# Post and route of a graph layer with a mixture of experts: two stages merged into one that works in groups of seven tiles, and rows gathered by the experts

### Which function is being tuned?

```python
def _L0_gnn_ref(x_normed, ...):
    enh = node_features + 0.1 * query_emb
    Q, K, V = enh @ Wq + bq, ...            # (N, 4, 64)
    scores = einsum(Q[dst], K[src] + 0.2 * rel_w[relation]) / 8
    w = segment softmax of scores over dst
    agg = segment_sum(w * V[src], dst)
    msgs = where(deg > 0, agg, V)
    x = msgs @ Wo + bo + node_features
    return (x - mean) / sqrt(var + 1e-05) * gamma + beta
def _L0_ffn_ref(xt, ...):
    top_p, top_idx = top_k(softmax(xt @ Wr + br), 2)
    xn = (xt - mean) * rsqrt(var + 1e-05)
    h = gelu((xn * ln_g[e] + ln_b[e]) @ W1[e] + b1[e])
    y = h @ W2[e] + b2[e]
    return sum over the two experts of weight * y
x = x + _L0_gnn_ref(_layernorm(x), ...)
x = x + _L0_ffn_ref(_layernorm(x)[None], ...)[0]
```

### What does the change do?

Nodes now writes a table `x1v` (normalised x with bias, and V in the heads' order) and a table `xb` (x plus beta) to HBM, and no longer clears `xs`. Post and route become one stage, unrolled in 71 rounds. Per-tile scalars are handled for groups of seven tiles (the last two groups have four and three): the inverse roots by ScalarE's Ln and Exp, the choice of experts and the ranks by VectorE and TensorE. Each expert has a region of fixed size in a table `slots`; for each node and choice GpSimd scatters 8 bytes into it, the node's number and its weight. The normalised rows go to a table `xn` in node order. Weights of six experts are loaded during this stage, two at the start of the experts. In the experts a block's 128 slots are loaded first, and GpSimd gathers the block's rows from `xn` by an indirect transfer, three blocks ahead, in one program with the adds.

```diff
-XW = D + 2
+SLOTS = -(-(E * NPAD + MT * P) // 512) * 512
+LINE = 2
...
+                sp.wait_ge(xo_ok, t.n + 1)
+                sp.dma_start(rows(a["x1v"], t.n * P, P)[:, 0:D], xo[t.slot][:, 0, :]).then_inc(xo_out[t.slot], 16)
+                sp.dma_start(rows(a["xb"], t.n * P, P), xo[t.slot][:, 1, :]).then_inc(xo_out[t.slot], 16)
                 sp.wait_ge(kv_ok, t.n + 1)
                 sp.dma_start(rows(a["kvtab"], t.n * P, P), kv[t.slot][:]).then_inc(kv_out[t.slot], 16)
+                for w in range(WPT):
+                    sp.dma_start(rows(a["x1v"], t.n * P, P)[:, D + w * HD:D + (w + 1) * HD].rearrange("(h n) d -> n h d", n=WIN),
+                                 kv[t.slot][w * WIN:(w + 1) * WIN, D:ROW].rearrange("n (h d) -> n h d", h=HEADS)).then_inc(kv_out[t.slot], 16)
...
+                pool.tensor_tensor(xo[b][:, 0, :], x1s[b][:], g.bo[:], ALU.add).then_inc(x1b_ok, 1)
+                pool.tensor_tensor(xo[b][:, 1, :], xin[b][:], g.beta[:], ALU.add).then_inc(xo_ok, 1)
...
+SIZES = (7, 7, 7, 7, 7, 7, 4, 3)
+GROUPS = len(SIZES)
+FIRST = tuple(sum(SIZES[:i]) for i in range(GROUPS))
+LAST = tuple(f + n - 1 for f, n in zip(FIRST, SIZES))
+GMAX = max(SIZES)
+Y_LAG = 2
...
+MIX_AT = turns_after(lambda i: LAST[i] + Y_LAG + 2)
+TURN_AT = turns_after(lambda i: MIX_AT[LAST[i]] + 3)
+CHOOSE_AT = tuple(TURN_AT[LAST[i]] + 2 for i in range(GROUPS))
+PLACE_AT = tuple(c + 1 for c in CHOOSE_AT)
+ROUNDS = PLACE_AT[-1] + 1
...
+            def fix_of(n):
+                i, j = group_of(n), slot_in(n)
+                v.wait_ge(x1v_in[n % X1], 16 * (n // X1 + 1))
+                v.wait_ge(msg_ok, n + 1)
+                v.copy_predicated(msg[n % 3][:], none[i % 2][:, j, :, None].to_broadcast([P, WPT, HD]),
+                                  x1v[n % X1][:, D:2 * D].rearrange("p (w d) -> p w d", w=WPT)).then_inc(fix_ok, 1)
+
+            def y_of(n):
+                i, j = group_of(n), slot_in(n)
+                if i >= 3:
+                    v.wait_ge(xn_ok, FIRST[i - 3] + j + 1)
+                    v.wait_ge(x2_out[i % 3], 16 * (i // 3))
+                v.wait_ge(po_ok, n + 1)
+                v.tensor_tensor(y[i % 3][:, j, :], po[n % 2], x1v[n % X1][:, 0:D], ALU.add).then_inc(y_ok, 1)
...
+            def yg_of(n):
+                i, j = group_of(n), slot_in(n)
+                v.wait_ge(mv1_ok, n + 1)
+                v.scalar_tensor_tensor(out=y[i % 3][:, j, :], in0=y[i % 3][:, j, :], scalar=mv1[:, n, 0:1], in1=g.gamma[:],
+                                       op0=ALU.subtract, op1=ALU.mult).then_inc(yg_ok, 1)
+
+            def x2_of(n):
+                i, j = group_of(n), slot_in(n)
+                v.wait_ge(rs1_ok, i + 1)
+                v.wait_ge(xb_in[i % 2], 16 * (i // 2 + 1))
+                v.wait_ge(yg_ok, n + 1)
+                v.scalar_tensor_tensor(out=y[i % 3][:, j, :], in0=y[i % 3][:, j, :], scalar=rs1[:, n:n + 1], in1=xb[i % 2][:, j, :],
+                                       op0=ALU.mult, op1=ALU.add).then_inc(x2_ok, 1)
...
+            def choose(i):
+                n, p, at = SIZES[i], i % 2, span(i)
+                wide = lambda ap: ap[:, 0:n, None].to_broadcast([P, n, E])
+                each = lambda ap: ap[:, None, :].to_broadcast([P, n, E])
+                v.wait_ge(pl_ok, LAST[i] + 1)
+                v.wait_ge(sd3_ok, i + 1)
+                v.tensor_tensor(lg[:, 0:n, :], pl[:, 0:n, :], sd3[:, at, None].to_broadcast([P, n, E]), ALU.mult).then_inc(lg_ok, 1)
+                v.wait_ge(lg_ok, i + 1)
+                link(v.tensor_tensor(lg[:, 0:n, :], lg[:, 0:n, :], each(g.br), ALU.add))
+                link(v.tensor_reduce(top1[:, 0:n], lg[:, 0:n, :], AX.X, ALU.max))
...
+                v.tensor_tensor(both[p][:, 0:n, :], h1[p][:, 0:n, :], h2[p][:, 0:n, :], ALU.add).then_inc(both_ok, 1)
+                v.wait_ge(both_ok, i + 1)
+                link(v.tensor_reduce(more[:], both[p][:, 0:n, :].rearrange("p t e -> p e t"), AX.X, ALU.add))
+                wait(v, pin_ok, i)
+                v.tensor_tensor(ran[1 - p][:], ran[p][:], more[:], ALU.add).then_inc(ran_ok, 1)
+
+            def place(i):
+                n, p, at = SIZES[i], i % 2, span(i)
+                v.wait_ge(ex_ok, i + 1)
+                link(v.tensor_scalar(ex1[:, at], ex[:, at], 1.0, None, ALU.add))
+                link(v.reciprocal(line[:, at, 0, 1], ex1[:, at]))
+                link(v.tensor_tensor(line[:, at, 1, 1], ex[:, at], line[:, at, 0, 1], ALU.mult))
+                v.wait_ge(pin_ok, i + 1)
+                v.tensor_tensor(off[:, 0:n, :], pin[:, 0:n * E].rearrange("p (t e) -> p t e", e=E),
+                                ecap[:, None, :].to_broadcast([P, n, E]), ALU.add).then_inc(off_ok, 1)
+                v.wait_ge(off_ok, i + 1)
+                for k, h in enumerate((h1, h2)):
+                    link(v.tensor_tensor(sel[:, 0:n, :], h[p][:, 0:n, :], off[:, 0:n, :], ALU.mult))
+                    link(v.tensor_reduce(posf[:, 0:n, k], sel[:, 0:n, :], AX.X, ALU.add))
+                v.tensor_copy(pos[:, at, :], posf[:, 0:n, :]).then_inc(place_ok, 1)
...
+            for r in range(ROUNDS):
+                if r < NT:
+                    msg_of(r)
+                if 0 <= r - Y_LAG - 1 < NT:
+                    stats1_of(r - Y_LAG - 1)
+                for n in due(MIX_AT, r):
+                    yg_of(n)
+                if r < NT:
+                    fix_of(r)
+                if 0 <= r - Y_LAG - 1 < NT:
+                    mv1_of(r - Y_LAG - 1)
+                for n in due(MIX_AT, r - 1):
+                    stats2_of(n)
+                for n in due(MIX_AT, r):
+                    x2_of(n)
+                if 0 <= r - Y_LAG < NT:
+                    y_of(r - Y_LAG)
+                for n in due(MIX_AT, r - 1):
+                    mv2_of(n)
+                for i in range(GROUPS):
+                    if i and r == FIRST[i] - 1:
+                        dens(i)
+                    if r == MIX_AT[LAST[i]] + 2:
+                        scales(i)
+                    if r == CHOOSE_AT[i]:
+                        choose(i)
+                    if r == PLACE_AT[i]:
+                        place(i)
...
+            for i in range(GROUPS):
+                pool.wait_ge(place_ok, i + 1)
+                for n in range(FIRST[i], LAST[i] + 1):
+                    for k in two:
+                        pool.indirect_dma_start(out=a["slots"], out_offset=bass.IndirectOffsetOnAxis(ap=pos[:, n, k:k + 1], axis=0),
+                                                in_=line[:, n, k, :], in_offset=None).then_inc(placed, 16)
+            pool.wait_ge(placed, 32 * NT)
...
+            def rs1_of(i):
+                act.wait_ge(consts, 3)
+                act.wait_ge(mv1_ok, LAST[i] + 1)
+                act.activation(l1[:, span(i)], mv1[:, span(i), 1], ACT.Ln, bias=g.eps[:, 0:1]).then_inc(l1_ok, 1)
+                act.wait_ge(l1_ok, i + 1)
+                act.activation(rs1[:, span(i)], l1[:, span(i)], ACT.Exp, scale=-0.5).then_inc(rs1_ok, 1)
...
+            def xn_of(n):
+                i, j = group_of(n), slot_in(n)
+                act.wait_ge(nms_ok, i + 1)
+                if i >= 2 and j == 0:
+                    act.wait_ge(xn_out[i % 2], 16 * (i // 2))
+                    act.wait_ge(px_ok, LAST[i - 2] + 1)
+                act.activation(xn[i % 2][:, j, :], y[i % 3][:, j, :], ACT.Identity, bias=nms[:, n:n + 1], scale=sx[:, n:n + 1]).then_inc(xn_ok, 1)
...
+                if r % 7 == 4 and r // 7 < E - 2:
+                    load_w(act, a, g, r // 7)
...
+                at = sp.value_load(g.first[0:1, bass.ds(t.n, 1)], min_val=0, max_val=SLOTS - P)
+                wait(sp, to_ok, t.n - 3)
+                sp.sem_inc(sp_seen, 1)
+                wait(sp, y_ok, t.n - (YS - 1))
+                sp.sem_inc(sp_seen, 1)
+                sp.dma_start(line[t.slot][:], rows(a["slots"], at, P)).then_inc(line_in[t.slot % 4], 16)
...
+            def gather(t):
+                wait(pool, px_ok, t.n - 3)
+                pool.sem_inc(y_seen, 1)
+                pool.wait_ge(to_ok, t.n + 1)
+                pool.sem_inc(y_seen, 1)
+                pool.indirect_dma_start(out=xs[t.slot % 4][:], out_offset=None, in_=a["xn"],
+                                        in_offset=bass.IndirectOffsetOnAxis(ap=to[t.slot][:, 0:1], axis=0)).then_inc(x_in[t.slot % 4], 16)
+
+            for n in range(3):
+                gather(Step(0, n, YS))
...
-            walk(pool, 0, MT - 1, add, period=YS)
+            def body(t):
+                gather(t + 3)
+                add(t)
+            walk(pool, 0, MT - 4, body, period=YS)
+            for n in range(MT - 3, MT):
+                add(Step(0, n, YS))
...
             def y_of(t):
-                b, x = t.slot, t.slot % 4
+                b = t.slot
                 e = expert(t)
                 v.wait_ge(py_ok, t.n + 1)
                 v.tensor_tensor(yb[t.par][:], py[:], b2[:, bass.ds(e * D, D)], ALU.add).then_inc(yb_ok, 1)
```

(228 more changed lines are left out.)

575 lines of the change are left out of this document (175 added, 400 removed).

### What did one profiled run look like?

How to read it: one execution, slowest core, us unless ns; L and a number is a source line. 1 busy time by engine, 2 the same in 40 slices (tenths; PEclk the granted TensorE clock), 3 DMA queues, 4 the chain that set the end, 5 groups by cost and what they waited for, 6 DMA issues and landing times. The chain is left out here.

```text
span 2714.1 us, 81557 instructions
## 1 busy us (share of the span) xinstructions
PE 2104.3 (78%) x23306; PEld 1705.2 (63%) x23307; DVE 1681.6 (62%) x5353; ACT 1145.1 (42%) x4423; POOL 1513.0 (56%) x1504
## 2 busy tenths in 40 slices
PE   2886777777777777777778588700499999999997
PEld 1554556565656556565656466500499999999997
DVE  5442788888888888888888699843233333333332
ACT  0553555555555555555555344400133333333332
POOL 2223777777777777777776577657233333333332
PEclk9997999999999999999999555555699999999999
DMA  4877999999999999999998444382122222222222
GB/s 123 255 253 233 290 301 300 300 300 299 299 300 299 300 298 301 299 298 301 299 299 273 97 108 102 85 314 103 56 39 36 38 38 36 38 38 36 38 38 28
DMA packets 478468, 507.91 MB, mean 187 GB/s; under 512 B 116338, under 2 KB 402675, under 8 KB 478276
## 3 DMA queue, kind: packets, MB, share of 16 engines
q0 software_dynamic: 100304, 286.87, 35.8%
q1 hardware_dynamic: 356932, 215.52, 27.0%
q10 hardware_dynamic: 21168, 4.83, 0.8%
HBM read 399.58 MB, written 107.41 MB: 187 GB/s over the span
## 5 line engine op out<-in xcount | busy, mean ns | idle before, releaser
L639 POOL DMA_INDIRECT edges_kv<-kvtab,g_idx x980 | 937.7, 957 | 314.1 <-issue 298.0
L1357 POOL DMA_INDIRECT out<-g_x,experts_to x105 | 255.6, 2434 | 536.8 <-DVE g_x L1391 530.5
L1418 ACT ACTIVATE g_x<-experts_ph,experts_gb 128x128 f32<-128x128 f32 x840 | 239.4, 368 | 527.6 <-PE experts_ph L1440 527.6
L1440 PE MATMUL experts_ph<-g_x 128*128 128x128 f32 x3360 | 394.8, 276 | 0.0
L1440 PEld LDWEIGHTS experts_ph<-g_x 128*128 128x128 f32 x3360 | 386.1, 193 | 0.1
L1451 PE MATMUL experts_py<-g_w2e,g_x 128*128 x1680 | 380.1, 379 | 0.8 <-issue 0.8
L709 ACT ACTIVATE edges_prT<-edges_ppT 128x512 f32<-128x512 f32 x245 | 146.3, 597 | 539.0 <-PE edges_ppT L784 538.9
L717 ACT ACTIVATE edges_pr<-edges_psc,edges_nm 128x128 f32<-128x128 f32 x980 | 346.2, 365 | 8.5 <-DVE edges_nm L662 8.2
L749 PE MATMUL edges_prel<-edges_oh,g_relp 64*128 64x256 bf16 x1470 | 125.0, 275 | 284.0 <-DVE edges_oh L653 284.0
L1451 PEld LDWEIGHTS experts_py<-g_w2e,g_x 128*128 128x128 f32 x1680 | 311.2, 190 | 39.1 <-issue 1.2
L689 DVE TENSOR_TENSOR edges_kT<-edges_pk,edges_rt 128x512 f32<-128x512 f32 x490 | 315.9, 686 | 24.5 <-PE edges_pk L762 8.2
(11 more groups left out here) (181 smaller groups left out, 2941.2 us busy)
## 6 DMA issues: line engine op xcount, KB each, us to landing
edges_q<-qtab SPq DMA_DIRECT2D x980, 64.0 KB
acctab<-edges_acc SPq DMA_DIRECT2D x245, 130.0 KB
edges_dt<-dts SPq DMA_DIRECT2D x245, 64.0 KB
edges_kv<-kvtab,g_idx POOLq DMA_INDIRECT x980
experts_xs<-xs SPq DMA_DIRECT2D x105, 129.0 KB
xs<-nodes_zero SPq DMA_DIRECT2D x52, 258.0 KB
kvtab<-nodes_kv SPq DMA_DIRECT2D x49, 256.0 KB, 2.5
qtab<-nodes_qo SPq DMA_DIRECT2D x49, 256.0 KB, 2.3
```

Of the source, the lines that this page charges most:

```text
L639: pool.indirect_dma_start(out=kv[n % 8][:, i, :], out_offset=None, in_=a["kvtab"], in_offset=bass.IndirectOffsetOnAxis(ap=g.idx[:, 4 * n + ...
L1357: pool.indirect_dma_start(out=a["out"], out_offset=bass.IndirectOffsetOnAxis(ap=to[t.slot][:, 0:1], axis=0), in_=y[t.slot][:], in_offset=N ...
L1418: last = act.activation(hT[b][:, m, :], ph[b][j][:, m % 4, :], ACT.Gelu, bias=gb[t.slot][:, 2 * KD + m:2 * KD + m + 1])
L1440: last = nc.tensor.matmul(ph[b][j][:, m % 4, :], w1t[b][:, c * H + m * P:c * H + (m + 1) * P], xT[b][:, c, :], start=(c == 0), stop=(c == ...
```

### What were the times without the change?

| | before |
|---|---|
| median of 3 runs | 2719.66 us (2715.92 to 2720.46) |
| the profiled execution | 2715.69 us, span 2714.1 us |
| TensorE busy | 2104.3 us (78%) |
| VectorE busy | 1681.6 us (62%) |
| GpSimd busy | 1513.0 us (56%) |
| ScalarE busy | 1145.1 us (42%) |
| mean DMA rate | 187 GB/s |

### What did the forecast say?

Post was taken as paced by VectorE, with TensorE close behind at half clock, and the experts by TensorE alone. 2719.7 - 150 (post and route) + 10 (nodes) + 30 (experts) = 2610 us, range 2545 to 2668.

### Did it help?

Change in run time: +1.2%.

| | before | after |
|---|---|---|
| median | 2717.91 us (2715.92 to 2720.46) | 2751.8 us (2747.3 to 2752.56) |
| ratio | | 1.0121, interval 1.0103 to 1.0138 |
| span of the profiled execution | 2714.1 us | 2745.5 us |
| TensorE, VectorE busy | 2104.3, 1681.6 us | 2139.6, 1591.9 us |

The kernel became 1.2% slower, where 2610 us was forecast. The spans, cut at the first gather of the edges and at the first hidden product of the experts, tell where the time went. Edges takes the same time in both: from its first gather to its last it is 1235.1 us before and 1234.6 after, so the second stretch changed in post and route alone.

The account below looks back on a forecast made before the run.

Parts of the forecast that it names:

- The step on nodes: Nodes stage: SyncE issues nine transfers a tile for four, more bytes in 256-byte pieces; about 0.2 us a tile, 10 us added.
- The step on post and route: Post and route, 430.3 us before, merged into one stage of 280 us; saves 150 us, all on the path.
- The 49 tiles: Merged post: VectorE loses small operations but gets the choice of experts; 4.5 us a tile, 220 us for 49.
- The rounds without a new message and the table: Merged post, after its 49 tiles: 22 thinner rounds and the table, 38 us.
- Start, barriers and first gather: Merged post, its two ends: start, barriers, first slots and first gather, 22 us.
- the 8-byte scatters hide behind post: Merged post: the 8-byte scatters, replacing route's 98 scatters of whole rows, hide on GpSimd, which post leaves idle.
- The step on the experts: Experts: each gather, issued behind the previous tile's add, lands after TensorE's turn is due; 0.3 us of 105 periods, 30 us added.
- The way to a slower kernel: Experts: gather queues behind the add in one DMA queue, 1.8 us late every tile (189 us), giving 2769 us; slower 0.04.

### Why was the prediction wrong?

**The main cause.** The forecast was 2610 us and faster; measured was 2751.8, 1.2% slower. The nodes stage, which makes the tables of K, V and Q and now two more, grew by 61.8 us because SyncE, which issues all of its transfers, has no time left: a tile's nine transfers keep its queue for 4.9 us, where the tile took 3.6 us before. With the four stores of V merged into one, and the same bytes written, the kernel took 2693.4 us, 0.85% faster than before. With three tiny transfers put back beside the merged store it took 2787.9 us, while the DMA engines moved less per second (177 GB/s) than in any other kernel here. That one store in four pieces is therefore enough to turn a gain into a loss. It is not the only such loss: with the experts' gathers alone issued one block earlier, and the four stores kept, the kernel took 2710.2 us, 0.2% faster than before. Of the 142 us between forecast and measurement 52 are this term in nodes, 85 are post and route, which saved 65 us and not 150, and 5 are the experts.

**The step on nodes (forecast 10 us, measured 62).** The prediction saw that SyncE issues nine transfers for four, but priced only the DMA engines' share, at 0.2 us a tile. The term that failed is the issue time, which was put at nothing. What was priced, the further bytes, is small: with V's stores merged the first gather of the edges starts at 251.1 us, 3.6 us later than before. The trace of before showed the issue time: a transfer kept SyncE's queue 0.34 to 0.38 us, and one that waited for nothing followed about 0.6 us after the start of the one before. Nine of them cannot fit into 3.6 us. SyncE waited 54 us for ScalarE's queries in 160 us of nodes, about 1.2 us a tile; that was nearly all the room there was, and the five further transfers took 2.5 us. The Trainium skill, in Trainium Kernel Development and Optimization, section Key Constraints, says that issuing from several engines "only saves the sequencer's issue time"; the traces agree that issue time can be what is short, at 0.72 of the DMA engines' time. No run here moved transfers to another engine.

**The step on post and route (forecast 150 us saved, measured 65).** The merged stage took 366 us, not 280, and this is the largest error of the sum. The two terms behind the tiles failed: 38 us for the thin rounds and the table, and 22 us for the start and the end.
- The 49 tiles: forecast 220 us, measured 223.4. That the size was right is luck. The forecast let VectorE and TensorE pace the tiles and started from 4.7 us a tile; in the trace of before the messages start 4.95 us apart on the mean. Afterwards TensorE was idle for a third of the time (39.89 us busy in 60) and VectorE for more (34.40); 36 us of it is at the start of groups, where VectorE waits for a whole group's sums. Loading them two tiles earlier won about 17 us.
- The rounds without a new message and the table: forecast 38 us, measured 80. They were priced as nearly empty, but each late tile passes in turn from ScalarE (normalise) to TensorE (transpose) to ScalarE (copy) to TensorE (router) in 2.0 us at about half clock (0.55 over these 80 us), and each group adds table loads on ScalarE and a chain of some 25 small VectorE operations. Only the first 59 of these 80 us bear on the end: from 1870.8 us GpSimd has the last 28 scatters before it, which it issues without a pause until 1906.1, and the last two groups' choices run beside them. No run changed these 80 us; that the chain, and then the scatters, set them is read from the timeline only.
- Start, barriers and first gather: forecast 22 us, measured 63. It is 20.7 us for the first group's 28 loads on SyncE (four of them take 1.88 us to issue, so this too is issue time), 14.5 us of scatters still to issue on GpSimd at 1.27 us each when the table is ready, 12.3 us of barrier and 14.9 us to the first hidden product. That the 8-byte scatters hide behind post, as the prediction said, failed for the last groups. Splitting the first group brought the first message 11.5 us forward and the last scatter 2.6 us: a start is worth little when the order of the loads holds the next groups.

**The step on the experts (forecast 30 us, measured 35).** This one held, mechanism and size. A gather issued behind the add of the tile just done lands late every second time, and two periods take 15.0 us for 14.5. With the gathers issued one block earlier the waits vanished and the kernel took 2710.2 us, 41.6 us less than the changed kernel. The way to a slower kernel that the forecast named, 1.8 us a block through gathers and adds in one queue, did not come, and that its 2769 us lies near the measured time is chance: adds and gathers side by side cost nothing once the order is right.

**What the change is worth.** With the merged store, the earlier gathers and the earlier sums together the kernel took 2633.6 us, 2.9% faster than before. The merging of post and route is a gain (65 us as it stood, 88 in that kernel, from the last gather of the edges to the first hidden product); the tables that it needs from nodes were issued at a price that was not counted.

### What carries over to other kernels?

Before transfers are added to a stage, add up their issue time on the queue that issues them, each with its gap, and compare it with the time of a tile: a queue that shows no busy engine, and no full DMA, can still set the pace. A sign of it in the wait lists is an issuing engine that waits for nobody while all others wait for DMA. When stages are merged into groups, price the fill of the first group and the drain of the last by their chain and by the issue time of what ends it, not by their work, and issue a gather or a load ahead of any wait for older results in the same program.

### What did the runs show of the hardware?

- The issue time of a transfer does not go by its bytes. In the nodes stage plain stores and loads of 128 rows took 0.33 to 0.40 us on SyncE, and a V store of 32 rows in four pieces of 256 bytes 0.33 us by itself, a quarter of the bytes for the same issue time (four of them with the gaps 1.84). One of 32 rows in four pieces of 16 bytes took 0.59 us (three with the gaps 2.21), although it moves 2 KB. Why the last is dearer stays open.
- In nodes the granted clock fell with the work: 1.00 (2.4 GHz) with TensorE busy 51.48 us in 60, 0.91 with 44.25 and 0.84 with 39.92. In post of the changed kernel it was 0.64 at 39.89 us, the mean of a stretch in which both levels occur.
- GpSimd's indirect add kept it 2.54 us or 1.66 us for the same work; both lengths stand in neighbouring periods, after the change as before it, and the median was 2.54 and 2.55. What decides between them stays open.
- Each change between ScalarE's Ln and Exp cost a table load of 1.28 us, 32 in post, 41 us of ScalarE's time:

```profile
1815.63 1.28 ACT L1177 ACT_TABLE_LOAD   x1
1816.93 0.30 ACT L1177 ACTIVATE post_l<-post_mv,g_eps 128x4 f32<-128x4 f32 x1
1817.24 1.28 ACT L1179 ACT_TABLE_LOAD   x1
1818.54 0.21 ACT L1179 ACTIVATE post_rs<-post_l 128x4 f32<-128x4 f32 x1
```

  The Trainium skill, in ScalarE: Activation LUTs, section Table sets: the hidden batching unit, lists a set that holds both functions, so that Ln and then Exp need one load. The trace differs: here each of the two has a load of its own, in every group.
